# Two elementwise steps of a linear-attention kernel read PSUM directly instead of a copy in SBUF

## What was changed

ScalarE copies only D and the state sums; P stays in PSUM. VectorE reads P from PSUM for the product with the gain and D from PSUM for the subtraction, and writes e to the place in `pds` that held P. The product still starts after ScalarE's copy. The bank is released to TensorE's next writes by `s_e` (e is made) instead of `s_pdc` (the copy is made).

```diff
             def pd_state(n, u, j, g, c, cu):
-                pe.wait_ge(s_pdc, n)
+                pe.wait_ge(s_e, n)
...
             def pd(n, u, j, g, c, cu):
...
                 if c == 0 and n >= 1:
-                    pe.wait_ge(s_pdc, n)
+                    pe.wait_ge(s_e, n)
                 pe.wait_ge(s_m, n + 1)
...
                     w = 2 * P + 2 * DK * (c < NC - 1)
-                    fn(pds[:, n % 8, 0:w], x_v[:, 0:w], ACT.Copy).then_inc(s_pdc, 1)
+                    fn(pds[:, n % 8, P:w], x_v[:, P:w], ACT.Copy).then_inc(s_pdc, 1)
...
-                    p_part, d_part = pds[:, n % 8, 0:P], pds[:, n % 8, P:2 * P]
+                    e_part = pds[:, n % 8, 0:P]
                     dve.wait_ge(s_pdc, n + 1)
-                    tt(p_part, p_part, gain[:, c * P:(c + 1) * P], ALU.mult).then_inc(s_pg, 1)
+                    tt(e_part, x_v[:, 0:P], gain[:, c * P:(c + 1) * P], ALU.mult).then_inc(s_pg, 1)
                     dve.wait_ge(s_pg, n + 1)
-                    tt(p_part, p_part, d_part, ALU.subtract).then_inc(s_e, 1)
+                    tt(e_part, e_part, x_v[:, P:2 * P], ALU.subtract).then_inc(s_e, 1)
```

## What the kernel has to compute

```python
# per head (16 heads, DK = DV = 32), GAMMA = 0.99, T = 512 steps
C_prev = GAMMA * C_QV
k_C = einsum('bhk,bhkv->bhv', k_t, C_prev)
G   = GAMMA * G + k_t[..., :, None] * k_C[..., None, :]
S_K = GAMMA * S_K + k_t[..., :, None] * k_t[..., None, :]
C_QV = C_prev + q_t[..., :, None] * v_t[..., None, :]
o_t = einsum('bhk,bhkv->bhv', q_t, einsum('bhij,bhjv->bhiv', S_K, C_QV) - G)
...
x = x + layernorm(attn(layernorm(x)) @ Wo)
h = silu(w1 x) * (w2 x); h = gelu(h1 h); h = gelu(h2 h)   # 128 -> 512 -> 512 -> 512 -> 128, with scales
x = x + layernorm(w3 h)
```

## Baseline

| what | before |
|---|---|
| time, median of 3 (range) | 213.61 us (213.27 to 215.46) |
| the profiled execution: its time, its span | 213.31 us, 211.5 us |
| spans of the 8 cores | 208.6 to 211.5 us |
| TensorE busy | 188.5 us (89%) |
| VectorE busy | 140.6 us (66%) |
| ScalarE busy | 90.3 us (43%) |
| GpSimd busy | 60.1 us (28%) |
| L589, ScalarE's copy of P, D and sums | 32 times, mean 424 ns |
| L738, VectorE's P * gain | 32 times, mean 395 ns, median 292, longest 1379 |
| L740, VectorE's subtraction of D | 32 times, mean 399 ns |
| L748, VectorE's masked scores, read from PSUM | 32 times, mean 687 ns |

### Profiler output for the unedited kernel

How to read it: one execution, slowest core, us unless ns; L and a number is a source line. 1 busy time by engine, 2 the same in 40 slices (tenths; PEclk the granted TensorE clock), 3 DMA queues, 4 the chain that set the end, 5 groups by cost and what they waited for, 6 DMA issues and landing times.

```text
span 211.5 us, 8385 instructions; the slowest of 8 cores (208.6 to 211.5 us)
## 1 busy us (share of the span) xinstructions
PE 188.5 (89%) x3609; PEld 162.0 (77%) x3609; DVE 140.6 (66%) x407; ACT 90.3 (43%) x218; POOL 60.1 (28%) x93
## 2 busy tenths in 40 slices
PE   7395989999999997999999987999999997989960
PEld 2194878887889885788999876889899876778950
DVE  2517497999867997764596475754586794646752
ACT  2232343333343336565544335674233454459420
POOL 1066475878864221101021121211320100200011
PEclk9999699999999999999999999999999999999997
DMA  5999600000000000000000000000000000000001
GB/s 115 190 304 243 182 5 3 3 3 3 5 5 3 3 6 0 5 3 0 3 3 3 3 2 28 3 3 5 3 3 3 3 28 0 3 2 0 5 27 29
DMA packets 5831, 6.55 MB, mean 31 GB/s; under 512 B 544, under 2 KB 3872, under 8 KB 5792
## 3 DMA queue, kind: packets, MB, share of 16 engines
q1 hardware_dynamic: 5792, 5.98, 10.7%
HBM read 5.45 MB, written 0.52 MB: 28 GB/s over the span
## 4 chain that ended last, share of the span: by engine, by line
PE 59%; DVE 18%; issue 8%; DMA 4%; POOL 4%; ACT 4%; SPq 1%; POOLq 0%; DVEq 0%; ACTq 0%
PE ps L325 8%; PE ps L283 7%; PE ps L284 7%; PE ps L312 5%; PE ps L384 5%; PE ps L372 5%; DMA kkv<-w_qk 4%; PE ps L343 4%; PE ps L282 4%; PE ps L430 4%; PE ps L352 3%; DVE pm L748 3%; DVE wt L755 2%; PE ps L463 2%; DVE pds L738 2%
## 5 line engine op out<-in xcount | busy, mean ns | idle before, releaser
L793 POOL TENSOR_TENSOR root<-ve,minus_half 128x2 f32<-128x2 f32 x16 | 11.2, 702 | 67.6 <-DVE ve L649 44.2
L589 ACT ACTIVATE pds<-ps 128x320 f32<-128x320 f32 (+1 forms) x32 | 13.6, 424 | 34.4 <-PE ps L329 25.1
L748 DVE TENSOR_TENSOR pm<-ps,table 128x512 f32<-128x512 f32 x32 | 22.0, 687 | 3.4 <-PE ps L384 2.8
L738 DVE TENSOR_TENSOR pds<-pds,table 128x128 f32<-128x128 f32 x32 | 12.6, 395 | 15.1 <-ACT pds L589 14.9
L325 PE MATMUL ps<-pm,kkv 128*32 128x128 f32 x512 | 20.7, 279 | 2.2 <-DVE pm L748 2.2
L755 DVE TENSOR_TENSOR wt<-ps,table 128x512 f32<-128x512 f32 x32 | 21.7, 679 | 0.0
L814 POOL TENSOR_TENSOR kkv<-kkv,table 128x256 f32<-128x256 f32 x16 | 9.9, 623 | 37.6 <-ACT kkv L533 36.1
L325 PEld LDWEIGHTS ps<-pm,kkv 128*32 128x32 f32 x512 | 12.2, 109 | 8.8 <-issue 7.6
L533 ACT ACTIVATE kkv<-ps 128x512 f32<-128x512 f32 x16 | 9.6, 598 | 16.2 <-PE ps L284 16.2
L283 PE MATMUL ps<-hid_lo,wh_hi 128*128 128x256 f32 x64 | 16.1, 290 | 0.4 <-DVE hid_lo L717 0.4
L372 PE MATMUL ps<-qs,kt 32*128 32x128 f32 x256 | 16.1, 321 | 0.0
(11 more groups left out here) (122 smaller groups left out, 518.9 us busy)
## 6 DMA issues: line engine op xcount, KB each, us to landing
table<-tables SPq DMA_DIRECT2D x1, 580.0 KB, 8.3
kkv<-w_qk SPq DMA_DIRECT2D x2, 256.0 KB, 6.4
kkv<-w_kv SPq DMA_DIRECT2D x2, 256.0 KB, 7.6
gel<-w SPq DMA_DIRECT2D x2, 256.0 KB, 11.1
pre<-h SPq DMA_DIRECT2D x2, 256.0 KB, 10.9
oe<-h SPq DMA_DIRECT2D x2, 256.0 KB, 9.1
x<-h SPq DMA_DIRECT2D x2, 256.0 KB, 7.8
out<-outt SPq DMA_DIRECT2D x4, 128.0 KB, 2.1
```

Of the source, the lines that this page charges most:

```text
L589: fn(pds[:, n % 8, 0:w], x_v[:, 0:w], ACT.Copy).then_inc(s_pdc, 1)
L738: tt(p_part, p_part, gain[:, c * P:(c + 1) * P], ALU.mult).then_inc(s_pg, 1)
L748: tt(pm[:, n % 2], a_v, lower, ALU.mult).then_inc(s_m, 1)
```

## Measured

The kernel now needs 0.65% less time.

| | before | after |
|---|---|---|
| median of 20 runs each | 213.97 us | 212.50 us |
| ratio after to before, 95% interval | | 0.9935 (0.9917 to 0.9953) |
| profiled execution: time, span of its slowest core | 213.31 us, 211.5 us | 212.52 us, 210.7 us |
| VectorE busy | 140.6 us | 135.6 us |
| scores of item 2 to scores of item 15, on each of 8 cores | 54.55 to 54.60 us | 52.55 to 52.60 us |

The ratio is 1.4 us of 213.97. In some executions of any kernel here, two of the 20 of before among them (233.72 and 235.41 us), several cores run at a lower granted clock and the time is some per cent longer, and the ratio leaves those out.

A forecast was written before the change was run, and what follows sets the result against it. TensorE was taken to bound the kernel's middle, busy 89% of the span, and VectorE only the weight-split stage, up to about 56 us. Sum: 213.6 - 1.7 - 0.1 = 211.8 us, range 210.7 to 213.3.

The forecast's parts named there:

- step on the wait: TensorE holding the next state products until e is made: costs nothing, as mask product (0.68 us) outlasts state products (0.57 us).
- The reading of who is held: VectorE beside GpSimd's weight splits: SBUF-only operations are held, 0.28 us becoming 1.34 us; ones with a PSUM operand are not.
- the 0.41 us product: VectorE product reading PSUM in the weight-split stage: said to keep to 0.41 us beside the same splits.
- most of the removed delay was hidden: Weight-split stage: near 6 us of VectorE delay goes, mostly hidden by TensorE's fills; 1.7 us of its 2.2 us wait recovered.
- The 0.5 us taken off for splits that would meet other operations: Weight-split stage: only 1.7 of TensorE's 2.2 us wait counted as recovered, since some splits will meet other SBUF-only operations.
- the shorter copy gives 0.1 us: ScalarE's copy loses 128 of 320 columns, about 0.1 us, rarely on the path: 0.1 us gained in all.

## Looking back

### Why the prediction was nearly right, and where its step on the wait failed

**The main cause.** The change freed two VectorE operations from being held up by GpSimd's weight splits. Before, e was made by two 128x128 operations with all operands in SBUF; alone each took 0.29 us, but beside a split on GpSimd up to 1.38 us, and each of the 94 that lasted over 0.32 us on the eight cores overlapped a split. With one operand in PSUM all 64 of a core lasted 0.28 to 0.29 us. From the scores of item 2 to those of item 15 a core took 54.56 us before and 52.58 us after; TensorE sat idle in it for 2.2 us before, 1.9 us of that for the mask product that VectorE makes behind the two operations, and for 0.6 us after, all of it the new wait. With the change in the first 11 items alone, those made beside the splits, that stage took 52.4 us and the ratio was 0.9947; with the change in the other 21 items alone it took 54.8 us and the ratio was 1.0015. With the subtraction alone reading D from the SBUF copy again, that operation again lasted up to 1.36 us and the stage took 53.35 us. That the splits are the other party is read from the overlaps; no run moved them.

The Trainium skill, page "SBUF — State Buffer", section "Who interferes with whom", states: "A DVE instruction with two SBUF inputs contends with a GpSimd instruction that reads SBUF". It adds that with at most one input there, outside the two-port modes, there is no contention. These traces agree: up to 1.38 us with two SBUF inputs beside a split, 0.27 to 0.29 us with one. Whether the normalisation of the next paragraph ran in such a mode no run here shows.

**The reading of who is held** was right for the operations that were changed, but wider than the traces. The prediction took it that any operation on SBUF alone is held. A reduction of one SBUF operand kept to 0.67 us beside the splits, while the normalisation, also with one large operand in SBUF, went from 346 to 1385 ns. Nor does the 0.41 us product that it named beside the splits overlap one: it starts at 28.40 us, between the splits that end at 27.13 and begin at 28.82 us. Others of its kind in the same trace do overlap one and took 0.41 us too.

**That most of the removed delay was hidden** held. The prediction put the delay at near 6 us of VectorE and the gain at 1.7 us, most of the 2.2 us that TensorE waited for the mask product. VectorE's product and subtraction fell by 0.106 and 0.112 us on average (395 to 289 ns and 399 to 287), 7.0 us over 32 items, and the stage by 1.98 us. The wait for the mask product is gone. The 0.5 us taken off for splits that would meet other operations was a guess: in the profiled execution after, one operation of the second unit's normalisation did meet them (1385 ns), which is one reason why VectorE's busy time fell by 5.0 us and not by 7.0, but TensorE did not wait for it.

**That holding the bank costs nothing** was the step that failed. The prediction argued that TensorE, which now waits for e before its state products, would have waited for the mask product behind e anyhow, and set the mask product's 0.68 us against the 0.57 us of the state products alone. That pair was read in one of the few slots where nothing else lies between. In most slots TensorE also has the output state products of an earlier item between the new wait and the products that need the mask, 1.01 us together, while the mask product ended only 0.60 us after e. So e can be late where the mask product is not, and what then follows starts up to 0.4 us late. With the new wait alone the kernel was slower, ratio 1.0036 (1.0014 to 1.0057), and the stage 0.54 us longer. Within the change e comes sooner and TensorE still waits for it twice, 0.6 us. One of these waits, between the scores of items 13 and 14, cost 0.22 us, and the kernel with the change in the first 11 items alone does not have that loss.

**That the shorter copy gives 0.1 us** did not show: with P copied as before and all else changed, the stage took 52.6 us, as with the short copy.

**The size.** 1.8 us was forecast and 1.4 us measured, less than the 1.98 us of the stage. So the forecast came near partly by luck: the stage gained more than its 1.7 us, and losses for which the prediction had no term took some of it back. One is TensorE's clock. In the profiled executions it was granted 1.2 GHz for about 3 us after a wait near 126 us on 6 of 8 cores, and on 2 of 8 before, and such a core takes 1.5 us longer, which makes 0.76 us for the mean core. One execution of each overstates it: the mean granted clock was 0.9773 in 29 runs of before and 0.9752 in 19 of after, of another batch, and the difference on 210 us is an estimated 0.4 us. Why more cores have it is not shown: kernels that gained nothing had it on 7 and 5 cores. The other is the metric, the slowest of eight cores. With the change in the first 11 items alone the mean span of a core fell by 2.1 us (210.36 to 208.22 us, over 29 and 5 runs) at the same mean clock, as the stage did, but that of the slowest core by 1.4 us (211.62 to 210.24 us): the cores lay further apart. Whether that holds for the whole change is not shown, nor is its reason.

### What to carry to other kernels

Look for VectorE operations whose longest instance is several times their median and ends with a GpSimd operation. If one operand also lies in PSUM, try reading it there: here it cost no more and took the operation out of the other's way. Price the gain by what the bounding engine waited, not by VectorE's busy time: here 7.0 us of VectorE gave 2.0 us of TensorE. When a buffer is held longer, add up everything that stands in program order between the new wait and the next wait that already bound, since all of it starts late.

### What the runs showed of the hardware

- One operand in PSUM cost nothing: 128x128 f32 took a median of 292 ns with P in SBUF and in PSUM alike, and the subtraction 292 ns with D in SBUF and 287 ns in PSUM, read from the same bank that ScalarE had just copied from.
- A VectorE reduction of one SBUF operand, 128x512, kept to 0.67 us beside the splits, while operations of two SBUF operands a quarter of its size took up to 1.38 us. A normalisation (TENSOR_SCALAR) of one 128x128 SBUF operand, 346 ns alone, took 1385 ns beside a split.
- Eight cores gave the stage length within 0.06 us of one another in five of the eight traces and within 0.21 us in the others, though the time of a kernel varied by over 1 us from run to run. A difference of 0.2 us could be read there that the timings could not tell from none.
- The same idle wait of 2.0 us in the same place was followed by a granted clock of 1.00 on some cores and 0.50 on others, of one kernel and in one execution.
